# Layer 3 experts on routed slots instead of on all tokens, rows moved by indirect DMA

## What was changed

The layer norm writes the tokens row by row into xr, 130 floats for each of the two choices: 128 numbers, the number of the row that the result is to go to, and the gate. The routing works out a slot for each of the 8192 choices (expert x 1280 + place; a dropped choice gets a number that is out of bounds). POOL then sends the rows to a table in HBM (rows3, 10240 rows) with 64 indirect DMAs of 128 rows each. SP reads the table back into xs in four spans of experts. PE, ACT and DVE work on the slots: 80 tiles of 128 slots, in 24 chunks of 4, 4 and 2 tiles for each expert. DVE multiplies the result with the gate, and POOL sends each of the 80 tiles to a second table (outs3, 8192 rows) with an indirect DMA. When all are there, SP reads that table with 8 DMAs, DVE adds both rows of each token to x, and SP stores x. Both tables are filled with blank values earlier. The logits are made tile by tile, tokens on the output's rows, so that they need no turning back.

The diff, cut to its core (the declarations of views and semaphores and the renamed names of layer 2 are left out):

```diff
@@ sync
+            sp.wait_ge(k3.blank, 1)
+            sp.dma_start(rows3.rearrange("(p a r) c -> p a (r c)", p=128, r=8),
+                         blank.rearrange("p r c -> p (r c)").unsqueeze(1).broadcast_to([128, ST3 * NE3 // 8, 8 * W3])
+                         ).then_inc(dma_fill, 16)
+            sp.dma_start(outs3.rearrange("(p r) d -> p r d", p=128),
+                         blank[:, 0, 0:D].unsqueeze(1).broadcast_to([128, TOP3 * NT, D])).then_inc(dma_fill, 16)
             sp.wait_ge(layer_done, 1)
...
-            with sp.Fori(0, NG) as g:
-                sp.wait_ge(k3.acc, NE3 * g + NE3)
-                sp.dma_start(out[:, ds(TPG * g, TPG), :], x[:, ds(TPG * g, TPG), :]).then_inc(dma_out, 16)
+            sp.wait_ge(dma_slots, SLOTTED)
+            for n, (start, end) in enumerate(SPANS):
+                sp.dma_start(xs[:, start:end].rearrange("p e i c -> p (e i) c"),
+                             rows3[start * CAP3:end * CAP3].rearrange("(i p) c -> p i c", p=128)).then_inc(dma_span[n], 16)
+            sp.wait_ge(dma_slots, RETURNED)
+            for n in range(4):
+                for k in range(TOP3):
+                    rows_n = slice((k * 4 + n) * 2 * GW, (k * 4 + n + 1) * 2 * GW)
+                    sp.dma_start(yt[:, n, k].rearrange("p (j d) -> p j d", d=D),
+                                 outs3[rows_n].rearrange("(j p) d -> p j d", p=128)).then_inc(dma_span[n], 16)
+            for g in range(NG):
+                sp.wait_ge(k3.added, g + 1)
+                sp.dma_start(out[:, TPG * g:TPG * g + TPG, :], x[:, TPG * g:TPG * g + TPG, :]).then_inc(dma_out, 16)
@@ tensor
+                def logits(g):
+                    pe.wait_ge(front_sems.xT_evac, F3S["xT_evac"] + g + 1)
+                    for j in range(TPG):
+                        t = TPG * g + j
+                        mm = nc.tensor.matmul(bank[2][:, t * NE3:(t + 1) * NE3], xnT[:, g % 2, j * 128:(j + 1) * 128], wg3,
+                                              start=True, stop=True)
+                    mm.then_inc(front_sems.lg, 1)
...
             def experts3():
+                chunks = [(ex, i, min(TPG, ST3 - i)) for ex in range(NE3) for i in range(0, ST3, TPG)]
+                def features(q):
...
+                        if (ex, i) == (start, 0):
+                            pe.wait_ge(dma_span[span], 16)
...
+                    for j in range(n):
+                        mm = nc.tensor.transpose(bank[0][:, j * 128:(j + 1) * 128], xs[:, ex, i + j, 0:D], ident[:, :])
+                def up(q):
...
+                            mm = nc.tensor.matmul(bank[1 + 2 * r + k][:, 0:n * 128], w_in3[:, ex, c:c + 128],
+                                                  xsT[:, q % 2, 0:n * 128], start=True, stop=True)
+                def down(q):
+                    ex, i, n = chunks[q]
+                    pe.wait_ge(e.act, e3["act"] + 2 * q + 2)
+                    if q:
+                        pe.wait_ge(e.o_read, e3["o_read"] + q)
...
+                            mm = nc.tensor.matmul(bank[7][:, j * 128:(j + 1) * 128], hf[:, q % 2, f, j * 128:(j + 1) * 128],
+                                                  w_out3[:, 2 * ex + f], start=f == 0, stop=f == 1)
+                features(0)
+                for q in range(len(chunks)):
+                    if q + 1 < len(chunks):
+                        features(q + 1)
+                    up(q)
+                    if q:
+                        down(q - 1)
+                down(len(chunks) - 1)
@@ scalar (routing3 and experts3: copies of the transposed tokens and slots, Exp, Gelu; and the second copy of the rows)
+                for g in range(NG):
+                    second_rows(g)
@@ gpsimd
-            def first_activations():
-                for n in range(2 * NE3):
-                    pool.wait_ge(k3.gelu, n + 1)
-                    nc.gpsimd.tensor_tensor(hf[:, n], hf[:, n], ga[:, n % 3], MUL).then_inc(k3.act, 1)
+            def blank_rows():
+                step(nc.gpsimd.memset(blank, 0.0))
+                nc.gpsimd.memset(blank[:, :, D].bitcast(i32), NOWHERE).then_inc(k3.blank, 1)
+            def to_slots():
+                nc.gpsimd.iota(xr[:, :, :, D].bitcast(i32), [[B * S, TOP3], [128, NT]], base=0, channel_multiplier=1)
+                nc.gpsimd.drain().then_inc(k3.rows, 1)
+                pool.wait_ge(dma_fill, 32)
+                pool.wait_ge(k3.rows, NG + 1)
+                pool.wait_ge(k3.slots, 1)
+                for k in range(TOP3):
+                    for t in range(NT):
+                        n = k * NT + t
+                        nc.gpsimd.indirect_dma_start(
+                            rows3, bass.IndirectOffsetOnAxis(slots3[:, n:n + 1].bitcast(u32), 0), xr[:, k, t, :], None,
+                            bounds_check=NE3 * CAP3 - 1, oob_is_err=False).then_inc(dma_slots, 16)
+            def from_slots():
+                q = 0
+                for ex in range(NE3):
+                    for i in range(ST3):
+                        if i % TPG == 0:
+                            q += 1
+                            pool.wait_ge(e.o_read, e3["o_read"] + q)
+                        nc.gpsimd.indirect_dma_start(
+                            outs3, bass.IndirectOffsetOnAxis(xs[:, ex, i, D:D + 1].bitcast(u32), 0), xs[:, ex, i, 0:D], None,
+                            bounds_check=TOP3 * B * S - 1, oob_is_err=False).then_inc(dma_slots, 16)
...
             pool.wait_ge(keys_evac, 4)
+            blank_rows()
             spread_keys(g1)
@@ vector, route3: the products that made comb go, these come
+                step(stt(total, number, float(CAP3), place, MUL, ADD))
+                step(stt(total, total, float(-NOWHERE), kept, ADD, MUL))
+                step(reduce(small3[:, 3], by_expert(total), AX.X, ADD))
+                step(tensor_scalar(slots3, small3[:, 3], float(NOWHERE), None, ADD))
+                step(reduce(small3[:, 4], by_expert(kept), AX.X, ADD))
...
+                nc.vector.drain().then_inc(k3.slots, 1)
@@ vector, experts3
+                def scaled(q):
+                    ex, i, n = chunks[q]
+                    dve.wait_ge(e.o, e3["o"] + q + 1)
+                    for j in range(n):
+                        ins = tensor_scalar(xs[:, ex, i + j, 0:D], bank[7][:, j * 128:(j + 1) * 128],
+                                            xs[:, ex, i + j, D + 1:D + 2], None, MUL)
+                    ins.then_inc(e.o_read, 1)
...
+                for g in range(NG):
+                    view = x[:, TPG * g:TPG * g + TPG, :].rearrange("p j d -> p (j d)")
+                    dve.wait_ge(dma_span[g // 2], 16 + 16 * TOP3)
+                    for k in range(TOP3):
+                        ins = tensor_tensor(view, view, yt[:, g // 2, k, (g % 2) * GW:(g % 2 + 1) * GW], ADD)
```

More of the change, by code:

```diff
@@ L1044, in _ @@
             pe.wait_ge(dma_w[2], 2 * 16)
-            front(2, wg3, NE3)
+            routing3()
             experts3()
@@ new lines, in experts3, with features @@
+            def experts3():
+                widths = [min(TPG, ST3 - i) * 128 for ex in range(NE3) for i in range(0, ST3, TPG)]
+                def features(q):
+                    act.wait_ge(m.xT, T3 + q + 1)
+                    if q > 1:
+                        act.wait_ge(e.h, e3["h"] + 2 * q - 2)
+                    nc.scalar.copy(xsT[:, q % 2, 0:widths[q]], bank[0][:, 0:widths[q]]).then_inc(m.xT_evac, 1)
+                features(0)
+                for q in range(len(widths)):
+                    if q + 1 < len(widths):
+                        features(q + 1)
+                    for u in (2 * q, 2 * q + 1):
+                        act.wait_ge(e.h, e3["h"] + u + 1)
+                        if u > 2:
+                            act.wait_ge(e.act, e3["act"] + u - 2)
+                        nc.scalar.activation(ga[:, u % 3, 0:widths[q]], bank[1 + 2 * (u % 3)][:, 0:widths[q]],
+                                             ACT.Gelu).then_inc(e.nonlinear, 1)
@@ L1382, in _ @@
             ln_roots(7)
-            front(2, NE3)
-            act.wait_ge(k3.max, 1)
-            nc.scalar.activation(pr, pr, ACT.Exp).then_inc(k3.exp, 1)
+            routing3()
             experts3()
@@ L1543, in _ @@
             attention_norms(2, narrow)
[L1544 removed]
+            pool.wait_ge(layer_done, 7)
+            to_slots()
+            from_slots()
         @block.vector
@@ L2209, in _ @@
             ln_statistics(7)
-            front(2)
             route3()
```

242 lines of the change are left out of this document (124 added, 118 removed).

## What the kernel has to compute

```python
# x: 4096 tokens x 128; E=8 experts, K=2 choices, F=256
C = int(math.ceil(K * S / E * CAP_FACTOR))            # 2*4096/8*1.25 = 1280 slots
probs = softmax(xf @ Wg); top_vals, top_idx = top_k(probs, K)
flat_idx = top_idx.T.reshape(-1)                       # all first choices, then all second choices
cum = jnp.cumsum(one_hot(flat_idx, E), axis=0) - 1     # place of each choice in its expert
keep = loc < C
gates = top_vals * keep; gates = gates / max(gates.sum(-1), 1e-9)
buf = zeros((E, C + 1, h)).at[e_flat, l_flat].set(xk)  # tokens sorted into slots
hid = einsum('ech,ehf->ecf', buf[:, :C], W_in)         # 128 -> 512
a, g = split(hid, 2); hid = gelu(a) * g                # 256
out_e = einsum('ecf,efh->ech', hid, W_out)             # 256 -> 128
y = (out_e gathered for both choices * gates).sum(1)
x = x + tanh(g_ffn[3]) * y                             # xf is the layer norm of x
```

## Where the time went without the edit

| | us |
|---|---|
| median of 3 runs | 1491.09 (1489.89 to 1493.9) |
| the profiled execution, its own time | 1488.35 |
| its span in the trace | 1486.5 |
| mean granted clock of PE, as a share of full | 0.929 |
| PE busy | 1342.4 (90%) |
| DVE busy | 871.6 (59%) |
| ACT busy | 475.7 (32%) |
| POOL busy | 210.9 (14%) |
| transfers | 16.99 MB, mean 11 GB/s |

### Its profile

One profiled execution on the slowest core, in us unless ns is written; L12 is line 12 of the kernel. 1 busy time (PEld: TensorE's weight loads), 2 busy tenths in 40 slices (PEclk: granted clock), 3 DMA queues, 4 the chain that ended last, 5 costly groups with the idle time before them and its releaser, 6 DMA issues.

```text
span 1486.5 us, 21161 instructions
## 1 busy us (share of the span) xinstructions
PE 1342.4 (90%) x7285; PEld 779.3 (52%) x7287; DVE 871.6 (59%) x2331; ACT 475.7 (32%) x874; POOL 210.9 (14%) x237
## 2 busy tenths in 40 slices
PE   7899999987799779798499999969997999999998
PEld 5355665555344363376255555524443666666665
DVE  3777778677466677466634444435655744444444
ACT  2344444400234335422322222234545422222221
POOL 0310000013313451031010010032300500000000
PEclk9999999955799859989799999989998999999999
DMA  5200000210000020000000000000000000000000
GB/s 153 67 1 0 0 0 0 50 22 0 1 2 1 8 84 0 1 1 0 1 0 0 0 0 1 0 1 1 1 1 1 1 8 7 7 7 7 7 7 7
DMA packets 9966, 16.99 MB, mean 11 GB/s; under 512 B 2849, under 2 KB 8513, under 8 KB 8946
## 3 DMA queue, kind: packets, MB, share of 16 engines
q1 hardware_dynamic: 9906, 16.18, 3.8%
HBM read 14.08 MB, written 2.10 MB: 11 GB/s over the span
## 4 chain that ended last, share of the span: by engine, by line
PE 78%; DVE 11%; issue 6%; ACT 3%; POOL 1%; DMA 0%; DVEq 0%; POOLq 0%; SPq 0%
PE bank L981 14%; PE bank L919 9%; PE bank L991 8%; PE bank L935 5%; PE bank L470 5%; PE bank L345 4%; PE bank L393 4%; DVE nmax L1676 4%; PE bank L327 2%; PE bank L374 2%; PE bank L386 2%; PE bank L924 1%; PE bank L524 1%; PE bank L533 1%; PE bank L664 1%
## 5 line engine op out<-in xcount | busy, mean ns | idle before, releaser
L981 PE MATMUL bank<-big_b 128*128 (+1 forms) x512 | 228.5, 593 | 0.4 <-POOL big_a L1523 0.4
L2150 DVE TENSOR_TENSOR big_a<-big_a,bank 128x512 f32<-128x512 f32 x112 | 77.1, 688 | 117.6 <-ACT big_a L1339 117.6
L981 PEld LDWEIGHTS bank<-big_b 128*128 128x128 f32 x512 | 93.4, 190 | 99.0 <-issue 97.3
L1339 ACT ACTIVATE big_a<-bank 128x512 f32<-128x512 f32 x112 | 67.0, 598 | 235.6 <-PE bank L981 235.6
L919 PE MATMUL bank<-big_b 128*128 128x512 f32 (+1 forms) x288 | 138.9, 605 | 0.0
L991 PEld LDWEIGHTS bank<-big_b,big_a 128*128 128x128 f32 x1024 | 122.2, 192 | 23.9 <-issue 23.7
L991 PE MATMUL bank<-big_b,big_a 128*128 128x128 f32 x1024 | 122.4, 275 | 0.0
L2066 DVE TENSOR_TENSOR att<-att,bank 128x512 f32<-128x512 f32 (+1 forms) x72 | 49.5, 687 | 120.8 <-ACT att L1320 120.8
L1676 DVE TENSOR_REDUCE nmax<-bank 128x16 f32<-128x1024 f32 x64 | 78.4, 1225 | 69.8 <-PE bank L470 38.6
L2140 DVE SCALAR_TENSOR_TENSOR x<-bank,big_a,x 128x128 f32 (+1 forms) x256 | 72.1, 345 | 41.9 <-PE bank L991 41.9
L1320 ACT ACTIVATE att<-bank 128x512 f32<-128x512 f32 (+1 forms) x72 | 43.0, 597 | 167.6 <-PE bank L924 157.0
(11 more groups left out here) (347 smaller groups left out, 2114.1 us busy)
## 6 DMA issues: line engine op xcount, KB each, us to landing
x<-in_x SPq DMA_DIRECT2D x1, 2048.0 KB, 10.1
big_a<-in_mask SPq DMA_DIRECT2D x2, 1024.0 KB, 11.7
big_b<-in_w_in SPq DMA_DIRECT2D x1, 2048.0 KB, 7.7
out<-x SPq DMA_DIRECT2D x8, 256.0 KB, 2.3
big_b<-in_w SPq DMA_DIRECT2D x1, 1152.0 KB, 5.1
big_b<-in_w_out SPq DMA_DIRECT2D x1, 1024.0 KB, 11.0
big_b<-in_w2T SPq DMA_DIRECT2D x1, 576.0 KB, 6.0
big_b<-in_wkT SPq DMA_DIRECT2D x1, 512.0 KB, 5.0
```

Source lines behind the costliest of these rows:

```text
L981: mm = nc.tensor.matmul(bank[2 * r + k][:, :], w_in3[:, ex, c:c + 128], tokens, start=True, stop=True)
L1339: nc.scalar.activation(ga[:, n % 3], bank[2 * (n % 3)][:, :], ACT.Gelu).then_inc(k3.gelu, 1)
L2150: tensor_tensor(hf[:, n], ga[:, n % 3], bank[2 * (n % 3) + 1][:, :], MUL).then_inc(k3.act, 1)
```

## Forecast, written ahead of the run

PE was taken to bound the expert stage, 337 us. From 1127.55, norms, logits, routing, sends, span load, products, returns and read-back summed to a span of 1407.4, 79.1 below 1486.5; 1491.1 - 79.1 = 1412 us, range 1365 to 1535.

## Timing with the edit

Faster: a run takes 3.7% less time than it did.

The changed kernel takes 1434.99 us (median of 4 runs, 1431.57 to 1435.96), the kernel before beside it 1490.62 us (4 runs, 1489.89 to 1493.9). The ratio is 0.9628, with a 95% interval of 0.9607 to 0.9649: 3.7% faster, 55.6 us. The prediction said 1412 us, so 23 us of the forecast gain are missing. The range given for 8 in 10, 1365 to 1535, holds the time; the narrower one for the forecast case itself (c from 1.0 to 1.4), 1390 to 1425, does not, by 10 us. The profiled execution took 1435.75 us with a span of 1433.9.

A forecast was written before the change was run, and what follows sets the result against it.

The forecast's parts named there:

- the forecast case: POOL's time per indirect DMA from 1.0 to 1.4 us: kernel at 1390 to 1425 us, chance 0.42.
- c: Time one indirect DMA holds POOL: 1.3 us chosen, between bounds of 0.38 and 2.3.
- the sends: POOL's 64 indirect DMAs to the table after the routing: 83.2 us (64c), 85.5 with the last landing.
- the rival with 0.22: POOL is held by each transfer nearly to its landing (c over 1.9); 1552 us at 2.3; chance 0.22.
- The routing: Step 3, DVE's routing without POOL's products beside it: 23.2 us in place of 27.8, bounds 20 and 28.
- Step 2: Logits at the stage's front, at 1143.3; 2.6 us added for PE's half clock at the start.
- Step 6: First chunk transposed, then PE's products: 114.7 us plus 1.4 and 2.5 for the cold clock, to 1376.5.
- its last sentence: Prediction is wrong if c is not 1.3, small rows land slowly, or written-out instructions or returns slow the products.
- Step 7: After the products: last chunk scaled, 0.6 us, its two returns and the landing, 4.9, to 1382.0.
- crossover 1.35: Value of c at which the 80 returns, issued beside the products, would end with PE.
- Step 8: Reading back 4.19 MB at 240 GB/s, 19.5 us with the issue, then last adds 3.0 and store: end 1407.4.
- the fills: Two fill transfers (9.5 MB) issued in layer 0 take some 45 us on a free queue: no cost.

The follow-up runs named there:

- Experiment 3: Changed kernel with only the first 64 of 128 rows moved in each of the 64 sends and 80 returns: 1426.13 us.
- Experiment 6: Changed kernel with the bound of the returns set to 1, so nearly every row is skipped and results are missing: 1429.42 us.
- experiment 1: Changed kernel with the 80 returns left out and not waited for, so experts' results are missing: 1402.31 us, product stage 119.1 us.
- 2: Changed kernel with all 80 returns issued only after the last chunk is scaled: 1513.05 us, product stage 117.7 us.
- 5: Changed kernel with POOL's returns replaced by 80 plain transfers of 128 rows from SP, results missing: 1410.82 us, product stage 117.7 us.
- 4: Changed kernel with each expert's ten tiles cut into chunks of 4, 3 and 3 instead of 4, 4 and 2: 1426.93 us.
- 7: Changed kernel with experts 0 and 1 computed over all tokens during the sends, six experts by slots, 60 returns: 1454.88 us, ratio 0.9789 to the kernel before.
- 9: As 7, with a POOL drain ahead of every fourth send and ahead of returns 0, 4 and 8 of each expert: 1453.01 us.
- experiment 12: As 7, with a POOL drain before every eighth send and one in each expert's returns: 1428.23 us, ratio 0.9577 to the kernel before.

## Afterwards

### Why the prediction was right, and where it was off

**c was right, for part of the reason given.** 1.3 was forecast, 1.276 measured, and with it the sends came within 3 us. I had chosen between SP's 0.378 and a landing's 2.3 by what POOL takes for a product. Experiment 3 shows what I had wrong in the reason, "it must make an address for each of 128 rows": 64 rows fewer save 0.07 us. Nearly all of c is a price of the instruction. Experiment 6 says the same, where the rows were skipped. So it was luck that the price of a product over 128 x 512 (1.26) came so near: the two have nothing in common that a run shows. The time's place in the range of 8 in 10 owes much to its width, 170 us, nearly all of it from c.

**POOL is not held until a transfer lands**, the rival with 0.22. The distance is 1.276 with a landing of 2.3 behind it. The Trainium skill (DMA: Bandwidth & Descriptors, Anatomy of one DMA) gives about 2.0 us fixed for a DMA from this path; here 2.30 us lie between the start of the last send and SP's next step, so as a latency it agrees with the trace, and as a hold of POOL it doesn't.

**The routing was right**, 23.4 for 23.2: with POOL's products gone, DVE's copy of 64 columns takes 0.22 us and the cast 0.43, where the earlier trace rows had 1.32 and 1.38.

**Step 2, the front, was mis-sized by 6.0 us.** "I add 2.6 us for that": I let PE's clock rise after a few microseconds, as in the earlier trace rows. The granted clock was 0.50 (1.2 GHz) over all of 1134 to 1154, although PE was busy for 19.96 of those 20 us. Four transposes and the 8 small instructions of a group took 2.45 us (1137.38 to 1139.84). What the engine did there is transposes of 128 columns and products of 8 columns; in the earlier trace rows it rose during the first products of a layer. No run here tells whether the kind of work is the reason. But the clock has to be taken from a row with the same kind of work, not from any idle time's end. The clock again cost only what was forecast at the start of the product stage (1268 to 1280: 0.92), as the 119.1 of experiment 1 shows.

**Step 6, the products, was mis-sized by 17.2 us**, and this is the main miss. The prediction did name the place in its last sentence ("or the returns, slow the products"), but the sum had nothing for it: it held the returns to be POOL's affair as long as 80c fits beside PE. Experiments 1, 2 and 5 show that it is POOL's returns beside the products that cost it; 5 and 6 that it is POOL's instruction and not the data, 3 that it is not the bytes, 4 that it is not the order of chunks, and by the distance of the sends it is not the number in flight. What the trace after and 3, 7, 9 and 12 show in the place of "they lie under the products" is this: when indirect DMAs stand back to back on POOL, the first six disturb nobody. From about the seventh on (some 7.7 us into the row) ACT and DVE begin late what they could begin, by up to 1.8 us in the rows of eight of 12, 4.5 in those of 3, some 3 in rows of ten and 46 in a row of 64. PE comes late only because it waits for them. A drain before every fourth keeps them on pace nearly throughout; a drain before every eighth leaves ACT late, but by less than the dense part covers. How a busy POOL holds back two other engines the trace doesn't say, nor whether it is their waits or the start of their instructions; that they are held follows only from their rows, where the work waited for had been done. It is not the loading of their code: no instruction transfer starts between 1286 and 1300, around the first stall. Whether the row's count or its length in time decides is open too: the rows of eight in experiment 3 (9.6 us) and in 12 (10.2 us) differ little in both.

**Step 7** said that two returns are left behind the last chunk. Ten stood one behind the other from 1397.27 on, and six of them began after PE's last product: the last began at 1408.75, and 4.3 us came of it. POOL had stood idle 3.92 us before 1397.27, waiting for DVE, so the stalls held up the returns in turn. By c alone (crossover 1.35) POOL would have kept up.

**The start, +5.1**, belongs to no step. It arose before the changed stage, in layers with the same instructions: in experiments 1 and 7 the same norms began at 1124.87 and 1124.89. The changed kernel's granted clock from 520 to 560 was 0.54, and 0.60 in experiment 1, 0.61 before. So the change doesn't bring it. The clock is the only difference found, and no run shows that it makes the whole 5.1.

**Step 8 and the fills** came out as said, or better: reading back moved at 274 GB/s for the 240 assumed (the sum slips by 0.2 there, 1382.0 + 19.5 is 1401.5), and the two fills, 19.9 and 32.2 us to land in layer 0, delayed nothing that the rows show.

### What to carry to other kernels

A new engine's instruction must be priced twice: what it holds its own engine for, and what it does to the others while it stands in a row. The second price appears only when there is work to disturb, so "nothing else runs then" and "it lies under the products" are different claims. And when a wait names a releaser that had been done for microseconds, look at what a third engine was doing without a break. Look for the lateness at the engine that is late first (here ACT): the one that bounds the stage may have cover and hide it. Then check on the trace that an experiment's own pattern (rows of five, eight or ten, a limit that binds) is the one that was meant.

### What the runs showed of the hardware that was not expected

- An indirect DMA of 128 rows of 520 or 512 bytes occupies POOL for 1.276 us from one to the next, one of 64 rows for 1.206; with all but two row numbers out of bounds PE still waits 13.6 us in the product stage (14.5 with the rows).
- From about the seventh of them in a row on, ACT and DVE start late (ACT 0.92 us at the seventh, 2.8 at the tenth, DVE 34 and ACT 46 us within 64), while the DMAs themselves keep their distance. PE starts within 0.15 us of what it waits for. The Trainium skill (SBUF — State Buffer, SBUF: two separate sides) names a port that DVE and POOL share, with DVE's two-port operations holding up DMAs issued from POOL, and says that PE and ACT never wait there. Here the returns kept their 1.276 us with DVE at work, and ACT was late, so that port alone doesn't explain these runs.
- A drain on POOL costs 2.0 to 2.2 us behind rows of four to ten such DMAs. With one before every fourth, ACT was on time under all 64 sends; with one before every eighth it was up to 1.8 us late, and PE still busy for 20.00 of 20 us.
- PE's clock stayed at 1.2 GHz through 20 us of transposes and 8-column products in which it was busy without a break.

Not tried: dense experts under the sends with rows of at most five in the returns as well. By an estimate from the rows above, six experts at 14.7 us in place of 17.5 would save 16.8 us of experiment 12's product stage. But 60 returns with twelve drains take 60 x 1.276 + 12 x 2.1 = 102 us beside 88 us of products, so most of that would come back behind the last product.
